# Second cross attention of a six-layer decoder: steps of three key tiles in place of two, on one Trainium2 core

## The chip, the cores and the metric

The kernel is one program on one core of a Trainium2 chip. The metric is the device time of one execution in microseconds (us). Engines are named TensorE (PE in the rows, its weight loads PEld), VectorE (DVE), ScalarE (ACT), GpSimd (POOL) and SyncE (SP, which here only issues DMAs).

## The reference

Six residual layers over 1024 tokens of width 128, each followed by a layer norm without gains. The fifth is the one that is changed: cross attention to 6404 context rows, 16 heads of width 64, softmax without a mask.

```python
def _L1_xattn_ref(x, context, Wq, Wk, Wv, Wo, bo):      # H = 16, DH = 64, SCALE = DH ** -0.5
    q = (x @ Wq).reshape(b, n, H, DH)                    # n = 1024
    k = (context @ Wk * SCALE).reshape(b, m, H, DH)      # m = 6404
    v = (context @ Wv).reshape(b, m, H, DH)
    attn = softmax(einsum('bihd,bjhd->bhij', q, k))
    out = einsum('bhij,bjhd->bihd', attn, v).reshape(b, n, H * DH)
    return out @ Wo + bo

x = _layernorm(x + _L1_xattn_ref(x, ctx_1024, ...))      # fifth of six
```

## The kernel before

`cross_attention_stage` runs the heads one after another. The 6404 keys are 51 tiles of 128 rows (the last has 4) and 13 chunks of 512 (the last has 260). While head e is attended, the queries, keys and, for two heads at a time, values of the next one are projected between its steps, so every step of a head is a mix of two heads' work. The engines' orders are all written out by hand from one list, `Part.steps`, and are tied together by semaphores; `run` plays the parts: `first` (projections for head 0), `head_0`, then a loop of 7 times `odd` and `even`, then `head_15` and `ending`. Only `odd`, `even` and `head_0` project for a next head; only `odd` and `even` have everything.

A step of a head scores two key tiles (`pairs[j]`), four score pairs of 512 tokens each: `score` (L1178, L1179) multiplies split keys by split queries in two matmuls into one of three banks of `sc`; ScalarE's `weights` (L1270) takes the exponential into `p_full`, a ring of 6 tiles; GpSimd adds the tiles up in `p_sum` (L1320, the last tile L1325); and TensorE's `weigh` (L1165) multiplies the tiles of the step before by the values into `acc`. A tile of the ring is free when TensorE has weighed it and GpSimd has added it. Around this stand items, each of which takes one of two slots of two banks of `ring` in turn, and waits until the item two before it has been read out:

- Q, once a head: the next head's queries (L1115), copied by ScalarE (L1235), remainder by VectorE (L1353).
- K, 13 a head: a chunk of the next head's keys (L1120). ScalarE copies the upper 64 partitions to `k_up` (L1241), the lower 64 to `k_hl` (L1243) and later those again to `k_h1` (L1292); VectorE subtracts `k_up` from the slot's upper half (L1358) after the second copy.
- M, 52 a head: four a chunk, products of two token tiles with the chunk in the two halves of the array at once (L1137, L1139), reduced to maxima by VectorE (L1361).
- T: the maxima, gathered (L1385), transposed (L1144) and written into a row of the split queries (L1366), which the next head's first score waits for.
- U: the sums of the head before over partitions (L1150); VectorE takes the reciprocal (L1369) and multiplies ScalarE's copy of `acc` by it (L1382).
- Y: the output projection of the head before (L1157), added to `y` by VectorE (L1372).
- V, four tiles of values (L1129), copied by ScalarE (L1252); 11 groups in an `odd` head and 3 in an `even` one.

An item stands in a step at one of three places: `pre` (on TensorE after the third score pair), `mid` (between the last score and the weighing) or `post` (after the weighing). Before the change K stands in every second step, V in the steps between, two M after the weighing in most steps and one in the middle in seven steps, U after the weighing of step 4 and Y of step 6.

Of the kernel before, what the change touches and what calls it, by code (L numbers as in the profile page):

```python
# [17 lines left out]
NTOK = T // P  # L18
# [861 lines left out]
def cross_attention_stage(nc, A, g):  # L880
# [14 lines left out]
    pairs = [range(j, min(j + 2, NT)) for j in range(0, NT, 2)]  # L895
    NJ = len(pairs)
# [5 lines left out]
    RING = 6  # L902

    class Part:


        def __init__(self, sums, fills, ends, values):
            steps = [[[], [], []] for _ in range(NJ if sums else NCH + 3)]
            pre, mid, post = range(3)
            if ends:  # L910
                steps[4 if sums else 1][post] += [("U", 0, 0)]
            if fills and sums:
                steps[0][pre] += [("Q", 0, 0)]
                for n, c in enumerate(order):
                    steps[n if c >= OWN else 2 * c + 2][pre] += [("K", c, 0)]
                maxima = [("M", c, m) for c in order for m in range(NTOK // 2)]
                for j in range(1, NJ - 1):
                    here = {4: 1, 6: 1}.get(j, 2) if j <= 6 else -(-len(maxima) // (NJ - 1 - j))
                    for k in range(here):
                        steps[j][mid if j == 4 or k >= 2 else post] += [maxima.pop(0)]  # L920
                assert not maxima
                steps[NJ - 1][post] += [("T", 0, 0)]
            if ends:
                steps[6 if sums else 4][post] += [("Y", 0, 0)]
            if fills and sums:
                where = {item: (j, k) for j, step in enumerate(steps) for k, items in enumerate(step) for item in items}
                for n, c in enumerate(order):
                    assert where["K", c, 0] < where["M", c, 0]
                    assert n + 3 >= NCH or where["M", c, NTOK // 2 - 1] < where["K", order[n + 3], 0]
            elif fills:  # L930
                steps[0][pre] += [("Q", 0, 0)]
                for n, c in enumerate(order):
                    steps[n + 1][pre] += [("K", c, 0)]
                    steps[n + 2][mid] += [("M", c, m) for m in range(NTOK // 2)]
                steps[NCH + 2][mid] += [("T", 0, 0)]
            for v in values:
                at_step = min(v + 3, NCH + 1) if not sums else 2 * v + 3 if v < V_EARLY else 2 * (v - V_EARLY) + 5
# [28 lines left out]
    with ExitStack() as ctx:  # L966
# [25 lines left out]
                 "ring_free", "hi_done", "copy_done", "v_done", "top_done", "s_ps", "exp_done", "sum_done",  # L992
# [7 lines left out]
        class Where:  # L1000
# [10 lines left out]
            def buffer(self, t):  # L1011

                return (self.e * NT + t) % RING
# [87 lines left out]
        def _(pe):  # L1101
            def body(at_):
# [3 lines left out]
                def item(l, kind, c, t):  # L1106
                    slot, last_in = place_of(at_, l), before(part, l)
                    if last_in >= 0 and not part.freed[last_in]:
                        pe.wait_ge(S["v_done"], at_.filled_through(last_in))
                    elif last_in >= 0 or part is not first:  # L1110
                        pe.wait_ge(S["ring_free"], at_.free_through(last_in))
                    if kind == "Q":
# [47 lines left out]
                def weigh(t, e, before):  # L1160

                    lo, size = tiles[t]
                    pe.wait_ge(S["exp_done"], at_.heads(2 * NT, 2 * (before + t + 1)))
                    for h in range(2):
                        last = pe.matmul(acc[h * GROUP:(h + 1) * GROUP, :], v[0:size, t, e * GROUP:(e + 1) * GROUP],  # L1165
                                         p_full[0:size, (e * NT + t) % RING, cols(h)], start=(t == 0),
                                         stop=(t == NT - 1), skip_group_check=True)
                    last.then_inc(S["pv_done"], 1)
# [13 lines left out]
                for j, (pre, mid, post) in enumerate(part.steps):  # L1182
                    scores = [2 * t + h for t in pairs[j] for h in range(2)] if part.sums else []
# [18 lines left out]
                    if j == 0 and part.ends:  # L1202
                        for t in pairs[-1]:
                            weigh(t, prev, -NT)
                    if part.sums and j >= 1:
# [5 lines left out]
                        if part is even and groups[V_EARLY][0] in pairs[j - 1]:  # L1211
                            pe.wait_ge(S["v_done"], at(at_.i, NV, 2 * NV))
                        for t in pairs[j - 1]:
# [8 lines left out]
        def _(act):  # L1222
            def body(at_):
# [4 lines left out]
                def fill(l, kind, c, t):  # L1228
# [8 lines left out]
                    elif kind == "K":  # L1237
# [4 lines left out]
                                       ACT.Copy)  # L1242
# [13 lines left out]
                def weights(t):  # L1256

                    size = tiles[t][1]
                    if t >= RING or part is not head_0:
                        act.wait_ge(S["pv_done"], at_.heads(NT, t - RING + 1))  # L1260
                        if t >= RING:
                            act.wait_ge(S["sum_done"], at_.heads(N_SUM, max(1, t - RING)))
                        elif t == RING - 1:
                            act.wait_ge(S["fold_done"], at_.heads(1, 0))
                        else:
                            act.wait_ge(S["sum_done"], at_.heads(N_SUM, t - RING + 2))
                    for h in range(2):
                        n = 2 * t + h
                        act.wait_ge(S["s_ps"], at_.heads(2 * NT, n + 1))
                        act.activation(p_full[0:size, at_.buffer(t), cols(h)], sc[0:size, n % 3, :], ACT.Exp,  # L1270
                                       scale=GROUP ** -0.5).then_inc(S["exp_done"], 1)

                for j, (pre, _, _) in enumerate(part.steps):
                    copies = []
                    if part.sums:
                        for it in pre:
                            if it[1] == "Q":
                                fill(*it)
                        weights(pairs[j][0])
                    for it in pre:  # L1280
                        if it[1] != "Q" or not part.sums:
                            fill(*it)
                    if part.sums:
                        for t in pairs[j][1:]:
                            weights(t)
# [45 lines left out]
        def _(dve):  # L1331
# [5 lines left out]
            def body(at_):  # L1337
# [3 lines left out]
                for step in part_.steps:  # L1341
                    for l, kind, c, t in [it for items in step for it in items]:
# [3 lines left out]
                        if kind in "QK":  # L1346
                            hi += 1
                            dve.wait_ge(S["hi_done"], at_.heads(NCH + 1, NCH + 1 + hi))
# [1176 lines left out]
```

## Time and profile before

| | |
|---|---|
| median of 3 runs | 4589.14 us (4583.35 to 4604.32) |
| the profiled execution | 4601.56 us, span 4599.8 us |
| mean granted clock of TensorE | 0.949 of full speed |
| this stage's instructions | 2113 to 4490 us of the span |
| one turn of the loop (two heads) | about 286 us |

The span runs from the first to the last instruction of the profiled execution. Times in the rows are from its start. TensorE's matmuls are pipelined: the spacing of their starts is what they cost, and their printed durations overlap.

### The profile page before, as it was taken

How to read it: one execution, taken by the hardware profiler on the slowest of the kernel's cores; microseconds unless marked ns; L12 is line 12 of the kernel's file. 1: busy time of each engine (PE TensorE's matmuls, PEld its weight loads, DVE VectorE, ACT ScalarE, POOL GpSimd, SP SyncE). 2: the span in 40 equal slices, each digit the busy share in tenths (PEclk: the TensorE clock that was granted, in tenths of full speed). 3: DMA queues.
4: the chain of work that ended last, by engine and by line, in shares of the span. 5: the costliest groups of instructions: out<-in, count | busy, mean ns of one | idle time of the engine just before them, and what ended most of it. 6: DMA issues, size and time to landing. Idle time of an engine off the chain costs nothing. (4 is left out here: it accounts for less than half of the span.)

```text
span 4599.8 us, 69819 instructions
## 1 busy us (share of the span) xinstructions
PE 4145.5 (90%) x22142; PEld 2171.4 (47%) x22142; DVE 2855.1 (62%) x3533; ACT 2434.1 (53%) x4394; POOL 2890.9 (63%) x1636
## 2 busy tenths in 40 slices
PE   6999598989889896997999999999999999999973
PEld 2333365655556563333445454454544545444431
DVE  4888586877868694885554555555555555555406
ACT  1466375655657572463555555555555555555530
POOL 0000486777768681001788888888888888878870
PEclk8899799999999997898999999999999999999986
DMA  0000100000000000001000000000000000000000
GB/s 17 3 3 2 38 6 21 6 21 19 7 25 1 24 1 10 1 1 33 2 3 2 3 2 3 3 3 3 1 3 3 3 3 1 3 3 1 1 0 10
DMA packets 19991, 34.43 MB, mean 7 GB/s; under 512 B 3884, under 2 KB 12717, under 8 KB 19518
## 3 DMA queue, kind: packets, MB, share of 16 engines
q1 hardware_dynamic: 19646, 29.98, 2.1%
q8 instruction: 199, 3.26, 0.3%
q14 instruction: 146, 1.20, 0.1%
HBM read 29.44 MB, written 0.52 MB: 7 GB/s over the span
## 5 line engine op out<-in xcount | busy, mean ns | idle before, releaser
L1320 POOL TENSOR_TENSOR xat_p_sum<-xat_p_sum,xat_p_full 128x1024 f32<-128x1024 f32 x768 | 1836.3, 2391 | 227.2 <-ACT xat_p_full L1270 189.4
L1361 DVE TENSOR_REDUCE xat_part<-xat_ring 128x2 f32<-128x1024 f32 (+1 forms) x815 | 933.8, 1181 | 550.4 <-PE xat_ring L1139 547.5
L1270 ACT ACTIVATE xat_p_full<-xat_sc 128x512 f32<-128x512 f32 (+1 forms) x1632 | 870.4, 594 | 727.2 <-PE xat_sc L1179 691.0
L1165 PE MATMUL xat_acc<-xat_p_full,xat_v 128*64 128x512 f32 (+1 forms) x3264 | 792.0, 605 | 0.0
L1178 PE MATMUL xat_sc<-xat_q_hh,xat_k_hl 128*128 128x512 f32 (+1 forms) x1632 | 777.0, 476 | 15.2 <-ACT xat_p_full L1270 13.6
L1179 PE MATMUL xat_sc<-xat_q_lm,xat_k_h 128*128 128x512 f32 (+1 forms) x1632 | 645.5, 396 | 0.0
L1178 PEld LDWEIGHTS xat_sc<-xat_q_hh,xat_k_hl 128*128 128x128 f32 (+1 forms) x1632 | 303.4, 186 | 302.2 <-issue 156.4
L2052 POOL TENSOR_TENSOR loc_weights_n<-loc_probs,loc_rinv 128x512 f32<-128x512 f32 (+1 forms) x384 | 346.4, 923 | 155.4 <-DVE loc_rinv L2201 155.4
L1165 PEld LDWEIGHTS xat_acc<-xat_p_full,xat_v 128*64 128x64 f32 (+1 forms) x3264 | 197.1, 136 | 368.5 <-issue 289.8
L1179 PEld LDWEIGHTS xat_sc<-xat_q_lm,xat_k_h 128*128 128x128 f32 (+1 forms) x1632 | 305.3, 187 | 83.0 <-issue 45.4
L1358 DVE TENSOR_TENSOR xat_k_hl<-xat_ring,xat_k_up 64x512 fp32r<-64x512 f32 (+1 forms) x195 | 131.5, 674 | 341.6 <-ACT xat_k_hl L1243 341.6
L1137 PE MATMUL xat_ring<-xat_k_hl,xat_q_hh 64*128 64x512 f32 (+1 forms) x815 | 320.3, 450 | 17.9 <-DVE xat_part L1361 15.4
L2034 POOL TENSOR_TENSOR loc_sind<-loc_qk,loc_tab 128x512 f32<-128x512 f32 x192 | 241.6, 1280 | 131.4 <-DVE loc_squares L2113 85.5
L1139 PE MATMUL xat_ring<-xat_k_up,xat_q_hh 64*128 64x512 f32 (+1 forms) x815 | 321.6, 452 | 0.0
L834 DVE TENSOR_REDUCE L_xattn_top<-L_xattn_ring 128x1 f32<-128x512 f32 x434 | 274.6, 682 | 39.4 <-PE L_xattn_ring L620 38.3
L1137 PEld LDWEIGHTS xat_ring<-xat_k_hl,xat_q_hh 64*128 64x128 f32 x815 | 129.4, 185 | 357.0 <-issue 194.2
L729 ACT ACTIVATE L_xattn_p<-L_xattn_sc 128x1024 f32<-128x1024 f32 x196 | 193.9, 1024 | 129.6 <-PE L_xattn_sc L658 128.3
L766 POOL TENSOR_TENSOR L_xattn_o<-L_xattn_o,L_xattn_factor 128x144 f32<-128x144 f32 x24 | 10.7, 446 | 369.7 <-DVE L_xattn_o_new L846 369.7
L2024 POOL TENSOR_TENSOR loc_cosd<-loc_cosd,loc_sind 128x1024 f32<-128x1024 f32 x96 | 234.7, 2445 | 4.4 <-POOL loc_sind L2034 0.3
L1686 PE MATMUL loc_pr<-loc_w_hi,loc_xs_hi 128*128 128x512 f32 x288 | 132.1, 459 | 67.7 <-DVE loc_cosd L2107 35.4
L1120 PE MATMUL xat_ring<-xat_ctxT,xat_w_qk 128*128 128x512 f32 (+1 forms) x390 | 192.5, 575 | 0.0
L2197 DVE TENSOR_REDUCE loc_rsum<-loc_probs 128x4 f32<-128x640 f32 x192 | 156.0, 813 | 43.4 <-ACT loc_probs L1955 43.2
(419 smaller groups left out, 7091.8 us busy)
## 6 DMA issues: line engine op xcount, KB each, us to landing
loc_w_part<-in_L_ffn_w SPq DMA_DIRECT2D x18, 512.0 KB, 3.6
loc_w_o<-in_L_ffn_wo SPq DMA_DIRECT2D x6, 512.0 KB, 3.6
xat_ctxT<-in_ctxT SPq DMA_DIRECT2D x12, 256.0 KB, 2.7
xat_w_qk<-in_L_xattn_wqk SPq DMA_DIRECT2D x16, 128.0 KB, 2.0
loc_w<-in_L_ffn_w SPq DMA_DIRECT2D x6, 341.0 KB, 2.9
loc_w<-in_L_ffn_w SPq DMA_DIRECT2D x6, 192.0 KB, 2.4
L_xattn_keys<-in_ctxT SPq DMA_DIRECT2D x4, 256.0 KB
loc_rope<-in_rope SPq DMA_DIRECT2D x1, 1024.0 KB
```

The lines of the kernel that those rows point to most:

```text
L834: ins = dve.tensor_reduce(top[:, n % 2, t, r:r + 1], got, AX.X, ALU.max)
L1137: pe.matmul(slot[:, 0, 0:width], q_hh[0:GROUP, nxt, 2 * t * P:(2 * t + 1) * P], k_hl[0:GROUP, lo:lo + width], start=True, stop=True)
L1139: last = pe.matmul(slot[:, 1, 0:width], q_hh[GROUP:P, nxt, (2 * t + 1) * P:(2 * t + 2) * P], k_up[GROUP:P, n % 3, 0:width], start=True, st ...
L1165: last = pe.matmul(acc[h * GROUP:(h + 1) * GROUP, :], v[0:size, t, e * GROUP:(e + 1) * GROUP], p_full[0:size, (e * NT + t) % RING, cols(h) ...
L1178: pe.matmul(to, k_hl[:, lo:lo + size], q_hh[:, e, cols(h)], start=True, stop=False)
L1179: pe.matmul(to, k_h1[:, lo:lo + size], q_lm[:, e, cols(h)], start=False, stop=True)\
L1270: act.activation(p_full[0:size, at_.buffer(t), cols(h)], sc[0:size, n % 3, :], ACT.Exp, scale=GROUP ** -0.5).then_inc(S["exp_done"], 1)
L1320: pool.tensor_tensor(p_sum[:, e, :], first_in, p_full[:, at_.buffer(t), :], ALU.add)\
L1361: ins = dve.tensor_reduce(part[:, 2 * t:2 * t + 2, c], slot[:, :, 0:chunks[c][1]], AX.X, ALU.max)
L2024: pool.tensor_tensor(cosd[:, w, :], cosd[:, w, :], sind[:, w, :], ALU.add)\
L2034: last = pool.tensor_tensor(x4(sind[:, w, :])[:, :, a, :], x4(qk[:, w, :])[:, :, 1 - a, :], tb, ALU.mult)
L2052: last = pool.tensor_tensor(to, probs[:, n % 4, :, first:first + width], rinv[:, n % 4, :].unsqueeze(2).to_broadcast([P, 4, width]), ALU.mult)
```

## The change

A step takes three key tiles (six score pairs) in place of two, so a head has 17 steps in place of 26, and the ring `p_full` has 9 tiles in place of 6, counted from each head's start. K stands in steps 0 to 5, 7 to 9, 11 to 13 and 15; each chunk's four M stand in the step after it, two in the middle and two after the weighing (those of the last chunk after the weighing of step 15 and in the middle of step 16). U moves to step 7 and Y to step 11, both without M. V stands in the same steps as K in odd heads, and in steps 6, 10 and 11 in even ones. ScalarE signals the first copy of a key chunk by itself, and VectorE's subtraction waits for that one; an item that takes over a key's slot waits for the second copy as well. The ScalarE order within a step is three exponentials, the copies, three exponentials.

```diff
-    pairs = [range(j, min(j + 2, NT)) for j in range(0, NT, 2)]
+    triples = [range(j, min(j + 3, NT)) for j in range(0, NT, 3)]
...
-    RING = 6
+    RING = 9
...
+            keys_at = dict(zip(order, (0, 1, 2, 3, 4, 5, 7, 8, 9, 11, 12, 13, 15)))
             if ends:
-                steps[4 if sums else 1][post] += [("U", 0, 0)]
+                steps[7 if sums else 1][post] += [("U", 0, 0)]
             if fills and sums:
                 steps[0][pre] += [("Q", 0, 0)]
-                for n, c in enumerate(order):
-                    steps[n if c >= OWN else 2 * c + 2][pre] += [("K", c, 0)]
-                maxima = [("M", c, m) for c in order for m in range(NTOK // 2)]
-                for j in range(1, NJ - 1):
-                    here = {4: 1, 6: 1}.get(j, 2) if j <= 6 else -(-len(maxima) // (NJ - 1 - j))
-                    for k in range(here):
-                        steps[j][mid if j == 4 or k >= 2 else post] += [maxima.pop(0)]
-                assert not maxima
+                for c, j in keys_at.items():
+                    steps[j][pre] += [("K", c, 0)]
+                    places = ((j, post), (j + 1, mid)) if c == order[-1] else ((j + 1, mid), (j + 1, post))
+                    for n, (at_step, k) in enumerate(places):
+                        steps[at_step][k] += [("M", c, 2 * n + m) for m in range(2)]
                 steps[NJ - 1][post] += [("T", 0, 0)]
             if ends:
-                steps[6 if sums else 4][post] += [("Y", 0, 0)]
+                steps[11 if sums else 4][post] += [("Y", 0, 0)]
...
-                at_step = min(v + 3, NCH + 1) if not sums else 2 * v + 3 if v < V_EARLY else 2 * (v - V_EARLY) + 5
+                if not sums:
+                    at_step = min(v + 3, NCH + 1)
+                else:
+                    at_step = (PER * v + PER - 1) // 3 + 2 if v < V_EARLY else (6, 10, 11)[v - V_EARLY]
...
-                return (self.e * NT + t) % RING
+                return t % RING
...
+                        if last_in >= 0 and part.kinds[last_in] == "K":
+                            upper = sum(k in "QK" for k in part.kinds[:last_in + 1])
+                            pe.wait_ge(S["hi_done"], at_.heads(NCH + 1, NCH + 1 + upper))
...
                         act.activation(k_up[GROUP:P, order.index(c) % 3, 0:width], slot[GROUP:P, 0, 0:width],
-                                       ACT.Copy)
+                                       ACT.Copy).then_inc(S["up_done"], 1)
...
+                def buffer_free(t):
+
+                    if t >= RING:
                         act.wait_ge(S["pv_done"], at_.heads(NT, t - RING + 1))
+                        act.wait_ge(S["sum_done"], at_.heads(N_SUM, max(1, t - RING)))
+                    elif part is not head_0:
+                        held = NT - 1 - (NT - 1 - t) % RING
+                        act.wait_ge(S["pv_done"], at_.heads(NT, held - NT + 1))
+                        if held == NT - 1:
                             act.wait_ge(S["fold_done"], at_.heads(1, 0))
                         else:
+                            act.wait_ge(S["sum_done"], at_.heads(N_SUM, held - N_SUM))
...
+                    for n in scores[:3]:
+                        weights(n)
                     for it in pre:
+                        if it[1] != "Q" or not scores:
+                            fill(*it)
+                    for n in scores[3:]:
+                        weights(n)
...
-                        if kind in "QK":
+                        if kind == "Q":
+                            dve.wait_ge(S["hi_done"], at_.heads(NCH + 1, NCH + 2))
+                        elif kind == "K":
                             hi += 1
-                            dve.wait_ge(S["hi_done"], at_.heads(NCH + 1, NCH + 1 + hi))
+                            dve.wait_ge(S["up_done"], at_.heads(NCH, NCH + hi))
```

## Rows read from the trace of the kernel before

**Rows 1.** Part 1 of the page: busy time, share, instructions of each engine.

```profile
PE 4145.5 (90%) x22142; PEld 2171.4 (47%) x22142; DVE 2855.1 (62%) x3533; ACT 2434.1 (53%) x4394; POOL 2890.9 (63%) x1636
```

**Rows 2.** Windows: two middle heads, then the last head; busy time and instructions.

```profile
2764.10:3050.00 285.90, 283.07 (x1242) 139.82 (x1242) 155.41 (x144) 159.13 (x302) 240.58 (x101) 1.00 0.01 3
4330.00:4470.00 140.00, 113.58 (x449) 49.64 (x448) 13.07 (x8) 55.82 (x106) 123.15 (x52) 0.95 0.00 0
```

**Rows 3.** Timeline of GpSimd, end of the last head (start, length, line, count).

```profile
4389.15 72.93 POOL L1320 TENSOR_TENSOR xat_p_sum<-xat_p_sum,xat_p_full 128x1024 f32<-128x1024 f32 x29
```

**Rows 4.** Timeline of TensorE: one key projection; then two steps of an even head.

```profile
3001.78 1.02 PE L1120 MATMUL xat_ring<-xat_ctxT,xat_w_qk 128*128 128x512 f32 x2
...
4299.58 0.50 PE L1178 MATMUL xat_sc<-xat_q_hh,xat_k_hl 128*128 128x512 f32 x1
...
4301.66 1.94 PE L1165 MATMUL xat_acc<-xat_p_full,xat_v 128*64 128x512 f32 x8
4303.53 0.50 PE L1137 MATMUL xat_ring<-xat_k_hl,xat_q_hh 64*128 64x512 f32 x1
...
4304.19 0.50 PE L1178 MATMUL xat_sc<-xat_q_hh,xat_k_hl 128*128 128x512 f32 x1
...
4305.69 1.02 PE L1120 MATMUL xat_ring<-xat_ctxT,xat_w_qk 128*128 128x512 f32 x2
...
4309.64 0.50 PE L1178 MATMUL xat_sc<-xat_q_hh,xat_k_hl 128*128 128x512 f32 x1
```

**Rows 5.** Timeline of TensorE: the first scores of two steps of the last head.

```profile
4338.37 0.51 PE L1178 MATMUL xat_sc<-xat_q_hh,xat_k_hl 128*128 128x512 f32 x1
...
4342.41 0.50 PE L1178 MATMUL xat_sc<-xat_q_hh,xat_k_hl 128*128 128x512 f32 x1
```

**Rows 6.** Timeline of TensorE: fourth score of step 1; then step 10's maxima.

```profile
2916.12 0.50 PE L1178 MATMUL xat_sc<-xat_q_hh,xat_k_hl 128*128 128x512 f32 x1 [0.23 <-ACT xat_p_full L1270]
...
2968.36 0.49 PE L1137 MATMUL xat_ring<-xat_k_hl,xat_q_hh 64*128 64x512 f32 x1
...
2968.79 1.94 PE L1165 MATMUL xat_acc<-xat_p_full,xat_v 128*64 128x512 f32 x8
2970.65 0.49 PE L1137 MATMUL xat_ring<-xat_k_hl,xat_q_hh 64*128 64x512 f32 x1
...
2971.31 0.49 PE L1137 MATMUL xat_ring<-xat_k_hl,xat_q_hh 64*128 64x512 f32 x1 [0.15 <-DVE xat_part L1361]
...
2971.73 0.50 PE L1178 MATMUL xat_sc<-xat_q_hh,xat_k_hl 128*128 128x512 f32 x1
```

**Rows 7.** Timeline of VectorE: an ordinary step with a key; step 10.

```profile
2969.95 3.60 DVE L1361 TENSOR_REDUCE xat_part<-xat_ring 128x2 f32<-128x1024 f32 x3
...
3000.16 2.36 DVE L1361 TENSOR_REDUCE xat_part<-xat_ring 128x2 f32<-128x1024 f32 x2 [3.13 <-PE xat_ring L1139]
3004.06 0.69 DVE L1358 TENSOR_TENSOR xat_k_hl<-xat_ring,xat_k_up 64x512 fp32r<-64x512 f32 x1 [1.54 <-ACT xat_k_hl L1243]
```

**Rows 8.** Timeline of ScalarE: the first copy of the same key chunk.

```profile
3002.83 0.59 ACT L1241 ACTIVATE xat_k_up<-xat_ring 64x512 fp32r<-64x512 f32 x1 [0.70 <-PE xat_ring L1120]
```

**Rows 9.** Timelines of TensorE, VectorE and GpSimd around the reciprocal of one head.

```profile
2934.99 1.03 PE L1150 MATMUL xat_ring<-xat_p_sum,xat_ones 128*64 128x512 f32 x4
...
2936.07 3.36 DVE L1369 RECIPROCAL xat_inv<-xat_ring 128x512 f32<-128x512 f32 x1 [0.87 <-PE xat_ring L1150]
2939.56 1.34 DVE L1382 TENSOR_TENSOR xat_o<-xat_o_raw,xat_inv 128x512 f32<-128x512 f32 x1
2941.20 1.83 DVE L1361 TENSOR_REDUCE xat_part<-xat_ring 128x2 f32<-128x520 f32 x2 [0.31 <-PE xat_ring L1139]
...
2937.97 5.21 POOL L1320 TENSOR_TENSOR xat_p_sum<-xat_p_sum,xat_p_full 128x1024 f32<-128x1024 f32 x2 [0.71 <-ACT xat_p_full L1270]
```

**Rows 10.** The product's line by itself: duration min/median/max in ns.

```profile
L1382 DVE TENSOR_TENSOR xat_o<-xat_o_raw,xat_inv x16: 692/1390/2566, 2368.4 to 4470.1; 128x512 f32<-128x512 f32 x16
```

**Rows 11.** Groups of VectorE in the preamble, 2112 to 2200 us.

```profile
L1358 DVE TENSOR_TENSOR xat_k_hl<-xat_sc,xat_k_up 64x512 fp32r<-64x512 f32 (+1 forms) x13 | 8.8, 674 | 6.1 <-ACT xat_k_hl L1243 5.9
```

More of the change, by code:

```diff
@@ L894, in cross_attention_stage @@
     order = [*range(OWN, NCH), *range(OWN)]
-    pairs = [range(j, min(j + 2, NT)) for j in range(0, NT, 2)]
-    NJ = len(pairs)
+    triples = [range(j, min(j + 3, NT)) for j in range(0, NT, 3)]
+    NJ = len(triples)
     groups = [range(PER * c, PER * c + PER) for c in range(NT // PER)]
@@ L991, in cross_attention_stage @@
         names = ("consts", "set_up", "pool_set", "w_even", "w_odd", "wv_loaded", "wo_even", "wo_odd", "ctx_loaded", "ring_ps",
-                 "ring_free", "hi_done", "copy_done", "v_done", "top_done", "s_ps", "exp_done", "sum_done",
+                 "ring_free", "hi_done", "up_done", "copy_done", "v_done", "top_done", "s_ps", "exp_done", "sum_done",
                  "fold_done", "pv_done", "acc_free", "inv_done", "o_done", "y_sum")
@@ L1165, in weigh @@
                         last = pe.matmul(acc[h * GROUP:(h + 1) * GROUP, :], v[0:size, t, e * GROUP:(e + 1) * GROUP],
-                                         p_full[0:size, (e * NT + t) % RING, cols(h)], start=(t == 0),
+                                         p_full[0:size, at_.buffer(t), cols(h)], start=(t == 0),
                                          stop=(t == NT - 1), skip_group_check=True)
@@ L1182, in body @@
                 for j, (pre, mid, post) in enumerate(part.steps):
-                    scores = [2 * t + h for t in pairs[j] for h in range(2)] if part.sums else []
+                    scores = [2 * t + h for t in triples[j] for h in range(2)] if part.sums else []
                     for it in pre:
@@ L1202, in body @@
                     if j == 0 and part.ends:
-                        for t in pairs[-1]:
+                        for t in triples[-1]:
                             weigh(t, prev, -NT)
@@ L1210, in body @@
                                        if part is not head_15 else (LOOPS + 1) * NV)
-                        if part is even and groups[V_EARLY][0] in pairs[j - 1]:
+                        if part is even and groups[V_EARLY][0] in triples[j - 1]:
                             pe.wait_ge(S["v_done"], at(at_.i, NV, 2 * NV))
-                        for t in pairs[j - 1]:
+                        for t in triples[j - 1]:
                             weigh(t, e, 0)
@@ L1254, in fill @@
                            .then_inc(S["v_done"], 1)
-                def weights(t):
-                    size = tiles[t][1]
-                    if t >= RING or part is not head_0:
+                def buffer_free(t):
+                    if t >= RING:
                         act.wait_ge(S["pv_done"], at_.heads(NT, t - RING + 1))
-                        if t >= RING:
-                            act.wait_ge(S["sum_done"], at_.heads(N_SUM, max(1, t - RING)))
-                        elif t == RING - 1:
+                        act.wait_ge(S["sum_done"], at_.heads(N_SUM, max(1, t - RING)))
[3 more added lines that the diff above has]
+                        if held == NT - 1:
@@ L1264, in weights @@
                             act.wait_ge(S["fold_done"], at_.heads(1, 0))
                         else:
[L1266 to L1271, printed above, removed]
+                            act.wait_ge(S["sum_done"], at_.heads(N_SUM, held - N_SUM))
@@ L1273, in body, with weights @@
+                def weights(n):
+                    t, h = divmod(n, 2)
+                    size = tiles[t][1]
+                    if h == 0:
+                        buffer_free(t)
+                    act.wait_ge(S["s_ps"], at_.heads(2 * NT, n + 1))
+                    act.activation(p_full[0:size, at_.buffer(t), cols(h)], sc[0:size, n % 3, :], ACT.Exp,
+                                   scale=GROUP ** -0.5).then_inc(S["exp_done"], 1)
                 for j, (pre, _, _) in enumerate(part.steps):
@@ L1274, in body @@
                     copies = []
[L1275 to L1279, printed above, removed]
+                    scores = [2 * t + h for t in triples[j] for h in range(2)] if part.sums else []
                     for it in pre:
-                        if it[1] != "Q" or not part.sums:
+                        if it[1] == "Q" and scores:
                             fill(*it)
-                    if part.sums:
-                        for t in pairs[j][1:]:
-                            weights(t)
+                    for n in scores[:3]:
+                        weights(n)
@@ L1286, in body @@
+                    for it in pre:
+                        if it[1] != "Q" or not scores:
+                            fill(*it)
+                    for n in scores[3:]:
+                        weights(n)
                     if part.ends and j == 0:
```

## The prediction, made before the change was run

> **What bounds the kernel now.** I read the page first. TensorE is busy 90% of the span, every other engine at most 63% [rows 1]; the chain of waits at its end names the last stage only, so it says nothing of the stage that is changed. The windows come next: over two middle heads of this stage TensorE is busy 283.07 of 285.90 us, GpSimd 240.58, ScalarE 159.13, VectorE 155.41 [rows 2]. So in the 14 heads of the loop TensorE sets the time, and a wait that some other engine loses is worth nothing unless TensorE stands behind it. The last head is another case: there TensorE has 113.58 of 140 us and GpSimd's adds run back to back, 29 of them in 72.93 us [rows 2, 3].
>
> Then TensorE's timeline, from which all prices come. A step without key or value projection runs from 4299.58 to 4304.19, 4.61 us; one with a key projection to 4309.64, 5.45 us [rows 4]. Eight weighing matmuls take 1.87 us (4301.66 to 4303.53), 0.233 each. Six score matmuls, which would be 1.40 at that pace, take 1.50 (4304.19 to 4305.69), and eight with the turn to the weighing take 2.08 instead of 1.87: each change between groups of another tile shape (scores 128x128, weighing 128x64, maxima 64x128) costs 0.10. Two maxima after the weighing take 0.66, 0.33 each, and the way into them is in that. A key projection adds 0.84. In the last head, which has neither keys nor maxima, a step takes 4.04 [rows 5]. Nothing of these steps is idle: what the change can save on TensorE is switches and waits, not work.
>
> **The change, part by part.**
>
> *Three tiles a step.* A head has 51 key tiles: 26 steps become 17. Score and weighing matmuls stay the same in number. Each step has two switches (into the weighing, back to the scores), 0.20 us: 9 steps less are -1.8 us a head.
>
> *Maxima in the middle.* A maximum between scores and weighing stands between two other shapes. It runs from 2968.36 to 2968.79, 0.43 us instead of 0.33 [rows 6]: one switch more. Before, 7 steps of a head have one there; after, 13 steps have two each. 6 switches more: +0.6.
>
> *Waits of the maxima.* In the same step the two maxima after the weighing take 1.08 us (2970.65 to 2971.73) and not 0.66 [rows 6]: VectorE has its first reduction behind the key subtraction and runs three in 3.60 us [rows 7], 1.20 each, so the second maximum finds its buffer taken. By the schedule this comes in the three steps with a key projection and a maximum in the middle (8, 10, 12), at 0.42 or a little less: 1.2 us. After, 2.8 us of weighing lie between the pairs. With the first score of a step at 0, the key projection starts at 1.50 and ScalarE's first copy 1.05 later, as it does now (3001.78 and 3002.83 [rows 4, 8]); it ends at 3.14. The subtraction, 0.69, now starts right there and not behind the second copy: it ends at 3.86 [rows 7]. The maxima start at 3.85 and 4.18 (1.50, 0.84, three scores 1.40, switch 0.10), the second needs the key's buffer: free with 0.2 us to spare. Reductions end at 5.6 and 6.8, the next pair starts at 7.4. So -1.2, and no new wait in these steps. In odd heads value and key projection share a step and all maxima come some 0.9 later (a value projection has as many columns as a key projection, 0.84), with more room; the value projection wants the buffer of the last maximum at 2.36, and it is free at about 2.34 (two reductions end 2.36 after 3000.16, which is 0.12 ahead of that step's first score [rows 7]): nothing, at worst 0.2 in 8 steps.
>
> *Step 1.* The fourth score waits for ScalarE now (0.23 idle and a late start, about 0.4 in all [rows 6]), which does the copy of the sums first. With twelve weighings in step 0 ScalarE is nearly level: -0.3 to -0.4, and 0.1 for the projection that no maximum precedes. I take -0.4.
>
> These give -1.8 + 0.6 - 1.2 - 0.4 = -2.8 us a head.
>
> *The reciprocal, step 7.* This is the part that I expect to bite. The sums are multiplied at the end of step 7 and take about 0.95 (four matmuls at the weighing's pace); VectorE's reciprocal starts 1.08 after their start (2934.99 to 2936.07), takes 3.36, and the product follows at 2939.56 [rows 9]. In step 8 that is: reciprocal 0.12 to 3.48, product from 3.61. Now VectorE is through with it before the next maxima come: it is idle for 0.31 ahead of 2941.20 [rows 9]. After, step 8 has its own key subtraction queued behind the product on VectorE, and maxima in the middle. The product takes 0.69 in the one case without GpSimd's adds and 1.39 as a median, at most 2.57 [rows 10]; beside it an add is stretched, two take 5.21 [rows 9]. It seems to wait for the running add. GpSimd's add of step 8 starts when its first tile is ready, about 1.85, and lasts 2.4, so the product should end at 4.8 (1.2 long). Key subtraction to 5.5, release 0.1: in even heads the second maximum, due at 4.18, starts at 5.62: 1.44 lost. In odd heads the value projection needs the buffer of the sums: 3.48 + 0.1 against 2.36, 1.22 lost, and the maxima are then late enough. Mean 1.33. Bounds: product 0.69, then 0.95 and 1.22, mean 1.1; product 2.57, then 2.8 and 2.4, mean 2.6.
>
> The trace has the product at 1.39 us beside adds and 0.69 without [rows 10]. The Trainium skill (SBUF — State Buffer, Who interferes with whom) says that a VectorE instruction with two SBUF inputs and a GpSimd instruction that reads SBUF exclude each other for whole instructions; by that the product could last a whole add plus itself, 2.4 + 0.69 = 3.1 us, an estimate, and the loss of some 3 us would eat the -2.8 whole (4588); by the rows' median it stays near 1.3.
>
> *The output projection, step 11.* Its VectorE work is one add of 1024 columns, about the 1.2 of a reduction [rows 7]; the next value or first maximum comes later than that. Nothing; if the cover is gone, as in step 8, up to 1.
>
> *Subtraction beside the second copy.* In the preamble of this stage VectorE is busy nearly throughout and waits 5.9 us for the second copies before 13 subtractions [rows 11]. The wait falls by up to 0.6 each. Bounds 0 and -5.9; I take -3. Both engines then read one PSUM bank at once, ScalarE partitions 0 to 63, VectorE 64 to 127; no row shows that. If they took turns, the subtraction would start 1.23 after the first copy does, as now [rows 7, 8], 0.6 later, 0.4 past its cover in some 8 steps of 8 heads: +25. The Trainium skill (PSUM — Partial Sum Buffer, PSUM bank collisions raise a hardware error) has reads of different 32-partition quadrants of a bank running together cleanly; by that it costs nothing, and the trace of before cannot say, since there the subtraction follows the copy.
>
> *The ring of 9 buffers.* At a head's start tile 5 waits for the last add of the head before, now in step 1, some 11 us after the head's first score (about 7 for step 0, then first copy and exponentials), while that add follows weights that are out before the head ends. Nothing. GpSimd needs 50 adds of 72.93/29 = 2.51, 126 us a head, against 283/2 = 141: not the bound, and in the last head the bound either way: there 0.
>
> **Sum.** 14 loop heads at -2.8 + 1.33 = -1.5: -21. Head 0 has no sums and no late ScalarE copy: -1.8 + 0.6 - 1.2 = -2.4. Preamble -3. Together -26. The profiled execution took 4601.6 us (span 4599.8 and 1.8 around it) and would become 4575; it lies 12 above the median of the runs, and I take the difference to the median: 4589 - 26 = **4563**. With the bounds of reciprocal and preamble: 4557 to 4581.
>
> **Rivals.** 0.5% of the time, 23 us, is about what runs of this kernel tell from no change; the forecast lies just beyond it.
>
> 1. *The reciprocal is hidden too* (chance 0.20). For it: now it costs nothing, as maxima come late enough. Against: the order of VectorE's queue. It needs a product that is over, and the subtraction ahead of it or behind it done, by 4.1 in step 8. Then 14 x -2.8 - 2.4 - 3 = -45: 4544.
> 2. *Saved switches return as short waits* (0.15): the value projection late by 0.2 in 8 steps of 7 odd heads (+11), or the bank read by turns (+25). Between 4574 and 4590: no change that can be told.
> 3. *The product waits for nearly a whole add* (0.10): as in the row's maximum of 2.57 [rows 10]. The loss is 2.6 a head and not 1.33, +18: 4581. It depends on where GpSimd's add stands when the reciprocal ends; the three tiles of a step put it at 4.25, but a GpSimd that lags by a tile shifts that. The Trainium skill's rule on VectorE and GpSimd, named above, makes this worse, not better.
> 4. *Slower: the wait of the three steps comes back* (0.10). If the first middle maximum's reduction isn't over when the pair after the weighing starts, each of 13 steps in 15 heads pays the 0.42 that three steps pay now [rows 6]: +82, 4645. It has 1.7 us of cover; it decides against the change when VectorE runs later than that in most steps. The gain is eaten at 0.14 a step, slower by 0.5% from 0.25.
>
> The forecast keeps 0.45; of that two thirds fall beyond 0.5%. Faster 0.30 + 0.20 = 0.50; no change 0.15 + 0.15 + 0.10 = 0.40; slower 0.10. The range 4542 to 4592 holds all but the last.
>
> **What would show it.** TensorE's steps with a key: 8.06 us for three tiles (1.50 + 0.84 + 1.50 + 0.76 + 2.80 + 0.66), with a value 8.95. The step after the reciprocal 1.2 to 1.5 longer, the idle time before a maximum or the value projection put down to VectorE. The subtraction starting while the second copy runs, still 0.69. Two heads 283 us and not 286. Wrong would be: middle maxima that wait in ordinary steps, GpSimd's adds without gaps through a loop head, or a step 8 like its neighbours.

## The result, and the profile after

The changed kernel takes 4538.67 us (median of 4 runs, 4533.87 to 4551.62) against 4590.16 for the kernel before (4 runs): a ratio of 0.9888 [0.9856, 0.992], some 51 us faster. The forecast was 26 us faster, and the time lies 3 us below its range. Part 1 of the page after:

```profile
PE 4087.4 (90%) x22142; PEld 2186.6 (48%) x22142; DVE 2850.3 (63%) x3533; ACT 2408.6 (53%) x4394; POOL 2890.8 (64%) x1636
```

TensorE has as many instructions as before and is busy 58 us less [rows 1]; the other engines hardly change. The profiled run took 4551.62 us, 49.9 less than the one before. Where they come from is read off the query projection, 4 matmuls ahead of each head, in the views of its line in the kernel before, then after (duration min/median/max in ns, first and last start):

```profile
L1115 PE MATMUL xat_ring<-all_xT,xat_w_qk x64: 592/592/1223, 2115.0 to 4197.6; 128*128 128x512 f32 x64
```

```profile
L1119 PE MATMUL xat_ring<-all_xT,xat_w_qk x64: 592/593/1221, 2118.7 to 4151.1; 128*128 128x512 f32 x64
```

From the first to the last it was 2082.6 us and is 2032.4: 50.2 less, in the preamble, head 0 and 13 heads of the loop. By the starts of the matmuls in the two timelines the preamble gives 2.46, head 0 gives 7.29, and 13 loop heads 40.48, which is 3.1 each (143.0 to 139.9) where 1.5 was forecast. From there to the stage's last output projection another 3.4 are saved, and the stages ahead of this one took 3.7 longer in the execution after, so that 49.9 are left of the whole. The windows of two middle heads, with those of two stretches that are needed below (columns: length; busy time and instructions of PE, PEld, DVE, ACT, POOL; granted clock; DMA share; GB/s):

```profile
2472.98:2752.80 279.82, 275.33 (x1236) 141.12 (x1235) 153.24 (x142) 155.08 (x300) 238.92 (x101) 0.99 0.01 3
...
2541.64:2546.07 4.43, 4.43 (x16) 1.18 (x14) 1.83 (x2) 0.00 (x0) 3.29 (x2) 0.61 0.00 0
...
3381.04:3383.77 2.73, 2.73 (x15) 0.78 (x14) 1.83 (x2) 0.00 (x0) 2.65 (x2) 1.00 0.00 0
```

279.82 and not 285.90 [rows 2]. TensorE is still the bound, but 4.5 us of the two heads are idle now, and were 2.8. What stands behind the idle time is seen in the groups of TensorE's instructions over the whole stage (the maxima, then the values):

```profile
L1141 PE MATMUL xat_ring<-xat_k_hl,xat_q_hh 64*128 64x512 f32 (+1 forms) x815 | 297.8, 441 | 21.3 <-DVE xat_k_hl L1370 10.3 <-DVE xat_part L1373 10.1 <-DMA xat_ctxT<-in_ctxT 0.9
L1133 PE MATMUL xat_ring<-xat_w_v,xat_ctxT 128*128 128x128 f32 x714 | 98.3, 279 | 7.0 <-DVE xat_inv L1381 7.0
```

The 10.3 behind the key subtraction and the 7.0 behind the reciprocal are new. They are the forecast wait in step 8. In an even head on TensorE (scores, second maximum of the middle pair, weighing, next maxima):

```profile
2535.39 0.51 PE L1182 MATMUL xat_sc<-xat_q_hh,xat_k_hl 128*128 128x512 f32 x1
...
2541.21 0.49 PE L1141 MATMUL xat_ring<-xat_k_hl,xat_q_hh 64*128 64x512 f32 x1 [1.47 <-DVE xat_k_hl L1370]
...
2541.64 4.49 PE L1169 MATMUL xat_acc<-xat_p_full,xat_v 128*64 128x512 f32 x12
...
2546.07 0.49 PE L1141 MATMUL xat_ring<-xat_k_hl,xat_q_hh 64*128 64x512 f32 x1
```

and the same stretch on VectorE:

```profile
2535.51 3.36 DVE L1381 RECIPROCAL xat_inv<-xat_ring 128x512 f32<-128x512 f32 x1 [3.66 <-PE xat_ring L1154]
2538.90 1.46 DVE L1394 TENSOR_TENSOR xat_o<-xat_o_raw,xat_inv 128x512 f32<-128x512 f32 x1
2540.39 0.69 DVE L1370 TENSOR_TENSOR xat_k_hl<-xat_ring,xat_k_up 64x512 fp32r<-64x512 f32 x1
2541.11 2.36 DVE L1373 TENSOR_REDUCE xat_part<-xat_ring 128x2 f32<-128x1024 f32 x2
```

Reciprocal, product and subtraction run end to end, as the prediction had them queued, and the second maximum starts 5.82 us after the step's first score (forecast 5.62). In an odd head it is the value projection that waits, for the reciprocal (step from 2396.41 to 2406.48):

```profile
2396.41 0.51 PE L1182 MATMUL xat_sc<-xat_q_hh,xat_k_hl 128*128 128x512 f32 x1
...
2399.93 1.16 PE L1133 MATMUL xat_ring<-xat_w_v,xat_ctxT 128*128 128x128 f32 x8 [1.01 <-DVE xat_inv L1381]
...
2406.48 0.50 PE L1182 MATMUL xat_sc<-xat_q_hh,xat_k_hl 128*128 128x512 f32 x1
```

An ordinary key step after, on TensorE, the counterpart of [rows 4, 6]:

```profile
2578.13 0.50 PE L1182 MATMUL xat_sc<-xat_q_hh,xat_k_hl 128*128 128x512 f32 x1
...
2579.62 1.02 PE L1124 MATMUL xat_ring<-xat_ctxT,xat_w_qk 128*128 128x512 f32 x2
...
2581.97 0.50 PE L1141 MATMUL xat_ring<-xat_k_hl,xat_q_hh 64*128 64x512 f32 x1
...
2582.64 2.80 PE L1169 MATMUL xat_acc<-xat_p_full,xat_v 128*64 128x512 f32 x12
2585.36 0.50 PE L1141 MATMUL xat_ring<-xat_k_hl,xat_q_hh 64*128 64x512 f32 x1
...
2586.02 0.50 PE L1182 MATMUL xat_sc<-xat_q_hh,xat_k_hl 128*128 128x512 f32 x1
```

It takes 7.89 us, not 8.06: the middle pair is 0.67 (forecast 0.76) and the weighing 2.72 (forecast 2.80). Both differences are small, and both come 13 to 16 times a head. In the same step VectorE's subtraction (it answers to [rows 7]) and ScalarE's second copy start together at 2581.30:

```profile
2581.30 0.69 DVE L1370 TENSOR_TENSOR xat_k_hl<-xat_ring,xat_k_up 64x512 fp32r<-64x512 f32 x1 [0.94 <-ACT xat_k_up L1245]
```

```profile
2581.30 0.59 ACT L1247 ACTIVATE xat_k_hl<-xat_ring 64x512 fp32r<-64x512 f32 x1
```

In the preamble, the group of 13 subtractions waits 2.0 us for ScalarE and not 5.9 [rows 11]:

```profile
L1370 DVE TENSOR_TENSOR xat_k_hl<-xat_sc,xat_k_up 64x512 fp32r<-64x512 f32 (+1 forms) x13 | 8.8, 674 | 2.4 <-ACT xat_k_up L1245 2.0
```

### The profile page after: what moved, and what is told of

Same layout as the page of the kernel before. It is cut to its first block and busy times, and to the rows that moved or that the text cites. A ratio compares the mean times of both kernels' runs of the same rounds, so it can differ in the third digit from the quotient of the medians.

```text
span 4549.8 us, 70001 instructions
## 1 busy us (share of the span) xinstructions
PE 4087.4 (90%) x22142; PEld 2186.6 (48%) x22142; DVE 2850.3 (63%) x3533; ACT 2408.6 (53%) x4394; POOL 2890.8 (64%) x1636
## 5 line engine op out<-in xcount | busy, mean ns | idle before, releaser
L1280 ACT ACTIVATE xat_p_full<-xat_sc 128x512 f32<-128x512 f32 (+1 forms) x1632 | 845.9, 596 | 797.3 <-PE xat_sc L1183 774.4
L1169 PE MATMUL xat_acc<-xat_p_full,xat_v 128*64 128x512 f32 (+1 forms) x3264 | 769.3, 606 | 0.0
L1182 PE MATMUL xat_sc<-xat_q_hh,xat_k_hl 128*128 128x512 f32 (+1 forms) x1632 | 732.8, 449 | 8.4 <-ACT xat_p_full L1280 7.0
L1169 PEld LDWEIGHTS xat_acc<-xat_p_full,xat_v 128*64 128x64 f32 (+1 forms) x3264 | 210.2, 137 | 409.7 <-issue 271.5
L1141 PE MATMUL xat_ring<-xat_k_hl,xat_q_hh 64*128 64x512 f32 (+1 forms) x815 | 297.8, 441 | 21.3 <-DVE xat_k_hl L1370 10.3
L1143 PE MATMUL xat_ring<-xat_k_up,xat_q_hh 64*128 64x512 f32 (+1 forms) x815 | 298.0, 442 | 0.0
```

The costliest lines, as they stand in the source:

```text
L1141: pe.matmul(slot[:, 0, 0:width], q_hh[0:GROUP, nxt, 2 * t * P:(2 * t + 1) * P], k_hl[0:GROUP, lo:lo + width], start=True, stop=True)
L1143: last = pe.matmul(slot[:, 1, 0:width], q_hh[GROUP:P, nxt, (2 * t + 1) * P:(2 * t + 2) * P], k_up[GROUP:P, n % 3, 0:width], start=True, st ...
L1182: pe.matmul(to, k_hl[:, lo:lo + size], q_hh[:, e, cols(h)], start=True, stop=False)
```

## The experiments

Seven kernels ran. Ratios are to the kernel before on the same chip. It took 4594.46 us beside four of them, and 4599.43 beside the three that were built last ("the same steps, but behind the maxima", "maxima in pairs" and "one weighing run more").

**Reciprocal earlier by one weighing.** The sums are multiplied ahead of the weighing of step 7, not behind it, so VectorE starts 2.7 us sooner in the step.

```diff
-                steps[7 if sums else 1][post] += [("U", 0, 0)]
+                steps[7 if sums else 1][mid if sums else post] += [("U", 0, 0)]
```

> The changed kernel with the sums U of step 7 multiplied between the scores and the weighing and not after the weighing. Theory A (the gain is larger than forecast because the steps' fixed cost was mis-sized; the reciprocal's wait is as large as forecast and still paid): the reciprocal and product are over by 2.5 us into step 8, the waits of step 8 (1.24 us in odd heads, 1.74 in even ones) go, and with them the half-clock stretches that follow three of the even ones (1.7 us each): 7 x 1.24 + 7 x 1.74 + 5 = 26 us less than the changed kernel, about 4513. Rival B (the five microseconds of VectorE's work only move to another wait): no difference, 4539.

Measured 4508.66 us, 0.9813 [0.9793, 0.9832]; against the changed kernel's 0.9888 about 34 us less (28 of them can be followed in the two traces of the stage). The wait is gone. TensorE over the steps 7 and 8 of an even head (sums, weighing, step 8's maxima):

```profile
2521.20 1.08 PE L1154 MATMUL xat_ring<-xat_p_sum,xat_ones 128*64 128x512 f32 x4
2522.11 2.74 PE L1169 MATMUL xat_acc<-xat_p_full,xat_v 128*64 128x512 f32 x12
...
2528.64 0.49 PE L1141 MATMUL xat_ring<-xat_k_hl,xat_q_hh 64*128 64x512 f32 x1
...
2529.31 2.80 PE L1169 MATMUL xat_acc<-xat_p_full,xat_v 128*64 128x512 f32 x12
```

The middle pair takes 0.67 and waits for nothing; the product is over at 2527.27, before the key subtraction's turn at 2527.98. In the group of the maxima no idle time is left behind the subtraction:

```profile
L1141 PE MATMUL xat_ring<-xat_k_hl,xat_q_hh 64*128 64x512 f32 (+1 forms) x815 | 294.5, 439 | 12.4 <-DVE xat_part L1373 12.4
```

So this wait costs some 34 us: without it the change is worth 86 us and not 51. It is the fastest of all kernels here, faster than before and than the change.

**Reciprocal and output projection in the steps of their old numbers** (4 and 6, which have maxima; a step is three tiles now).

```diff
-                steps[7 if sums else 1][post] += [("U", 0, 0)]
+                steps[4 if sums else 1][post] += [("U", 0, 0)]
...
-                steps[11 if sums else 4][post] += [("Y", 0, 0)]
+                steps[6 if sums else 4][post] += [("Y", 0, 0)]
```

> The changed kernel with U after the weighing of step 4 and Y after that of step 6, both steps with maxima, as the kernel before has them. Theory A: the reciprocal now queues behind two reductions, starts at 1.3 us into step 5 instead of 0.1, and the value projection (odd heads) waits about 2.4 us, the second maximum (even heads) about 2.8, in place of 1.24 and 1.74: 14 x 1.2 = 17 us more than the changed kernel, up to 30 if the longer waits bring more half-clock stretches: 4556 to 4569. Rival C (where the two stand is what made the gain): all of the 51 us lost, 4590. Rival (the place does not matter): 4539.

Measured 4609.75 us, 1.0029 [1.0017, 1.004]; the expectation missed. In the list of items the sums of step 4 now come ahead of that step's last pair of maxima, and its second maximum waits out the reciprocal:

```profile
2367.41 1.03 PE L1154 MATMUL xat_ring<-xat_p_sum,xat_ones 128*64 128x512 f32 x4
2368.37 0.50 PE L1141 MATMUL xat_ring<-xat_k_hl,xat_q_hh 64*128 64x512 f32 x1
...
2371.90 0.79 PE L1141 MATMUL xat_ring<-xat_k_hl,xat_q_hh 64*128 64x512 f32 x1 [3.03 <-DVE xat_inv L1381]
```

**The same steps, but behind the maxima.** To see whether the order was the cause:

```diff
+            if ends and sums:
+                steps[4][post] += [("U", 0, 0)]
...
-                steps[11 if sums else 4][post] += [("Y", 0, 0)]
+                steps[6 if sums else 4][post] += [("Y", 0, 0)]
```

(the first edit stands after the loop that places the maxima).

> e2 mended: U behind the maxima of step 4 and not ahead of them, Y behind those of step 6, in the changed kernel. Theory A: the reciprocal queues behind two reductions, starts about 1.3 us into step 5; the value projection of odd heads waits 2.4, the second maximum of even heads 2.8, in place of 1.24 and 1.74: 14 x 1.2 = 17 us more than the changed kernel and up to 30 with half-clock stretches, so 0.992 to 0.995 of the kernel before. If the placement in e2 itself (the maxima behind the sums) was not the cause of its 1.003, this one is at 1.003 too.

Measured 4575.67 us, 0.9947 [0.9929, 0.9966], as expected: the order alone is worth some 38 us, and steps with maxima are still 27 us worse than the change's steps without. Its groups show why: the wait in step 8's manner is there as before, and sums and output projection now wait for VectorE's reductions as well (the sums' 15.3):

```profile
L1156 PE MATMUL xat_ring<-xat_p_sum,xat_ones 128*64 128x512 f32 x64 | 18.1, 645 | 33.5 <-POOL xat_p_sum L1337 18.2 <-DVE xat_part L1375 15.3
```

**The change without the early subtraction.**

```diff
-                            dve.wait_ge(S["up_done"], at_.heads(NCH, NCH + hi))
+                            dve.wait_ge(S["hi_done"], at_.heads(NCH + 1, NCH + 2 + hi))
```

> The changed kernel with the key subtraction behind the second copy again. Theory A: the subtraction ends 0.6 us later, at about 4.5 in a step, and in even heads and head 0 the second middle maximum, due at 4.2, waits 0.4 us in seven steps; odd heads have their maxima later and lose nothing; the preamble loses its 2.4: 8 x 2.8 + 2.4 = 25 us more than the changed kernel, 4564. Rival D (the early subtraction carries most of the gain): 4580 or more. Rival (off the path): 4539.

Measured 4581.49 us, 0.9963 [0.9948, 0.9977]: 34 us worse than the change, where 25 were expected. The middle pair of an even head's key step waits in its second maximum and takes 1.21 us:

```profile
2503.97 0.50 PE L1141 MATMUL xat_ring<-xat_k_hl,xat_q_hh 64*128 64x512 f32 x1
...
2504.75 0.49 PE L1141 MATMUL xat_ring<-xat_k_hl,xat_q_hh 64*128 64x512 f32 x1 [0.28 <-DVE xat_k_hl L1370]
2505.18 2.79 PE L1169 MATMUL xat_acc<-xat_p_full,xat_v 128*64 128x512 f32 x12
```

**The early subtraction alone, in the kernel before.** The kernel before with the new signal, and the waits that go with it:

```diff
-                                       ACT.Copy)
+                                       ACT.Copy).then_inc(S["up_done"], 1)
...
-                            dve.wait_ge(S["hi_done"], at_.heads(NCH + 1, NCH + 1 + hi))
+                            dve.wait_ge(S["up_done"], at_.heads(NCH, NCH + hi))
```

> The kernel before (steps of two tiles) with the early key subtraction alone: the first copy signals, the subtraction waits for it, and whoever takes the key's slot waits for the second copy too. Theory A: the 0.35 to 0.42 us waits of the second maximum in three steps a head go (1.1 us in 15 heads) and the preamble gains 2.4: 19 us less than the kernel before, 4571. Rival D (the early subtraction carries most of the gain): 4545. Rival (nothing): 4590.

Measured 4571.92 us, 0.9955 [0.9938, 0.9972], as expected. The pair behind the weighing takes 0.67, not the 1.08 of [rows 6], and the single maximum in the middle stays at 0.43:

```profile
2508.49 0.49 PE L1140 MATMUL xat_ring<-xat_k_hl,xat_q_hh 64*128 64x512 f32 x1
...
2508.92 1.94 PE L1168 MATMUL xat_acc<-xat_p_full,xat_v 128*64 128x512 f32 x8
2510.78 0.50 PE L1140 MATMUL xat_ring<-xat_k_hl,xat_q_hh 64*128 64x512 f32 x1
...
2511.45 0.50 PE L1181 MATMUL xat_sc<-xat_q_hh,xat_k_hl 128*128 128x512 f32 x1
```

**Maxima in pairs, in steps of two tiles.** On top of the last kernel:

```diff
-                    here = {4: 1, 6: 1}.get(j, 2) if j <= 6 else -(-len(maxima) // (NJ - 1 - j))
+                    here = 4 if j in (7, 9) else 2
```

> The kernel before (steps of two tiles) with the early key subtraction of e4 and with its maxima in pairs: the seven single maxima in the middle of a head become three pairs (steps 4, 7 and 9), two maxima after the weighing elsewhere. Theory A' (a single maximum in the middle costs 0.43 us, one of a pair 0.33; every step has a fixed cost of 0.29 us on TensorE, not the 0.20 of the forecast): 0.7 us a head less than e4 in 15 heads, 10 us, so 30 less than before; and what then still lies between this kernel and e1 (86 less than before), some 55 us, is the nine steps a head (9 x 0.29 x 15 = 39), the wait in step 1 (6) and ten more. Rival B' (0.20 a step, 0.10 for each step with a maximum in the middle): four switches a head less, 6 us below e4, and only 27 + 6 of the rest explained. Rival (the pairs cost waits on VectorE): slower than e4.

Measured 4608.1 us, 1.0018 [1.0001, 1.0035]: 29 us slower than the single maxima, the rival's side. The steps with the reciprocal's and the output projection's work now hold a pair each, and wait behind VectorE: over the stage the maxima are idle for 10.5 us behind the key subtraction, and the output projection for 16.5 behind the reductions. So as a whole it can't price a pair. One of its steps where nothing waits can: a middle pair takes 0.67 us, less than two single maxima's 0.86.

```profile
2516.74 0.49 PE L1140 MATMUL xat_ring<-xat_k_hl,xat_q_hh 64*128 64x512 f32 x1
...
2517.08 0.39 PE L1140 MATMUL xat_ring<-xat_k_hl,xat_q_hh 64*128 64x512 f32 x1
...
2517.41 1.94 PE L1168 MATMUL xat_acc<-xat_p_full,xat_v 128*64 128x512 f32 x8
```

**One weighing run more per step.** The fastest kernel, with the third tile of a step weighed behind the last maxima (in 13 steps a head):

```diff
-                        for t in triples[j - 1]:
+                        split = 2 if any(it[1] == "M" for it in post) else 3
+                        for t in triples[j - 1][:split]:
                             weigh(t, e, 0)
                     for it in post:
                         item(*it)
+                    if part.sums and j >= 1:
+                        for t in triples[j - 1][split:]:
+                            weigh(t, e, 0)
```

> e1 (U in the middle of step 7) with the twelve weighing matmuls of a step cut in two, eight ahead of the two last maxima and four behind them, in the steps that have maxima there. The work is the same, a step has one run of weighing more. Theory A' (a run of weighing has a fixed part: 1.00 us for 4, 1.87 for 8, 2.73 for 12, so 0.215 each and 0.14 once): the step gains 0.14 for the run, and 0.0 to 0.1 for the turn from the weighing to the scores: 12 steps in 15 heads, 25 to 45 us slower than e1. Rival B' (0.233 a matmul, 0.10 a turn): 18 slower. The last maximum of a step may wait 0.2 for its buffer besides, which the trace would show as idle time.

Measured 4573.23 us, 0.9942 [0.9921, 0.9963], against 0.9813 unsplit: 59 us, more than expected.

```profile
2535.33 1.94 PE L1169 MATMUL xat_acc<-xat_p_full,xat_v 128*64 128x512 f32 x8
2537.19 0.50 PE L1141 MATMUL xat_ring<-xat_k_hl,xat_q_hh 64*128 64x512 f32 x1
...
2537.62 0.50 PE L1141 MATMUL xat_ring<-xat_k_hl,xat_q_hh 64*128 64x512 f32 x1
...
2538.05 1.08 PE L1169 MATMUL xat_acc<-xat_p_full,xat_v 128*64 128x512 f32 x4
2539.06 0.50 PE L1182 MATMUL xat_sc<-xat_q_hh,xat_k_hl 128*128 128x512 f32 x1
```

```profile
2535.20 2.36 DVE L1377 TENSOR_REDUCE xat_part<-xat_ring 128x2 f32<-128x1024 f32 x2 [0.51 <-PE xat_ring L1143]
```

Eight weighings take 1.86 and four 1.01, together 2.87 against 2.72 in one run: 0.15 for the second run. The pair between them takes 0.86 and not 0.66, as the second maximum comes 0.86 us sooner after the middle pair and finds its buffer taken: VectorE's two reductions of that pair end at 2537.56, and it starts at 2537.62. Summed over a loop head the weighing is up by 1.96 us and the maxima by 2.05 (means by the matmuls' starts): half of the 59 us is the extra run, half a maximum's wait.

## Why the prediction was wrong in size

*What held.* TensorE set the time, and switches and waits were what was saved. The wait behind the reciprocal came in step 8, in the place of each parity and with the queue that was written down. In odd heads step 8 takes 10.07 us where a step with key and value takes 8.83: 1.24 (forecast 1.22). In even heads it is 9.63 instead of 7.90, 1.73 (forecast 1.44), the product lasting 1.46 and not 1.2. In four of seven even heads TensorE then ran at a lower clock: the granted clock over the twelve weighings is 0.61 in the window shown (most of it at 1.2 of the 2.4 GHz) and 1.00 in another head after the same idle time, and they take 4.43 and not 2.73 us. That is 1.0 a head in the mean of the even ones, which no term of the prediction held. Over all loop heads the step's wait comes to some 2.0 and not 1.33, and the experiment that removes it gives back as much (139.9 to 137.9 a head).

*What failed is the saving without the wait,* the line -1.8 + 0.6 - 1.2 - 0.4 = -2.8 us a head. The kernel without the wait shows -5.2 (143.02 to 137.86). By the starts of all matmuls of a loop head the scores with their key and value projections give -2.0 (forecast -1.8 and -0.4), the weighing -1.2 (forecast 0), the maxima -1.7 (forecast +0.6 and -1.2) and the rest -0.3 (forecast 0). So two terms make up nearly all of the 2.4.

**"Three tiles a step: -1.8".** The switch into the weighing and back to the scores was counted at 0.10 each, and the weighing itself at 1.87 / 8 = 0.233 a matmul, so that its length seemed the same however it is cut. It has a fixed part. The kernel before already showed it: four weighings of a head's step 0 run from 2773.41 to 2774.42,

```profile
2773.41 1.07 PE L1165 MATMUL xat_acc<-xat_p_full,xat_v 4*64 4x512 f32 x4
2774.42 0.50 PE L1178 MATMUL xat_sc<-xat_q_hh,xat_k_hl 128*128 128x512 f32 x1
```

1.01 us, where half of 1.87 is 0.94 (they are the last tile's, with 4 rows; four with 128 rows take the same 1.01 in the last experiment). With 4, 8 and 12 at 1.01, 1.87 and 2.73 the price is 0.215 a matmul and 0.15 a run. Most of the 0.15 looks like a turn to another shape: where the sums, which are 128x64 as well, follow the weighing (at 2934.99, [rows 9]), eight take 1.76.

```profile
2933.23 1.94 PE L1165 MATMUL xat_acc<-xat_p_full,xat_v 128*64 128x512 f32 x8
```

By that a step has a third turn, out of the weighing, which the prediction had hidden in its 0.233 a matmul. Nine runs fewer are -1.3; the weighing of a loop head went from 47.59 to 46.4, -1.2. The experiment with one run more per step shows the same 0.15 from the other side.

The Trainium skill (TensorEngine Tiling (Array Packing), Key Properties) says that changing the tiling mode drains TensorE, which bears on this: nearly every weighing stands between other shapes. The trace agrees: each such run has a price, 0.15 us beside the 0.10 at the scores, and some 0.1 of it is missing where the shape stays.

**"Maxima in the middle: +0.6".** This has the wrong sign. The 0.43 of a single maximum was read as 0.33 and one switch, and a pair as two maxima and one switch. A pair takes 0.67 in the middle as behind the weighing. So 13 pairs cost nothing extra, and seven single maxima at 0.10 are saved: -0.6 (17.46 to 16.88 a head for all maxima, from the kernel with the early subtraction alone to the change's odd heads). Against +0.6 that is 1.2.

*The waits of the maxima, -1.2,* are confirmed by doing the early subtraction alone: all maxima of a head go from 18.58 to 17.46 us, -1.1. That it costs nothing to read one bank from two engines is shown by the rows above: the subtraction takes 0.69 beside the second copy, as it did behind it. By the rule of the Trainium skill (PSUM — Partial Sum Buffer, PSUM bank collisions raise a hardware error) different quadrants of a bank can be read together; the trace agrees. The early subtraction is worth more in the change (some 34 us, 2.4 a loop head) than in the kernel before (some 21, 1.2 a loop head): in steps of three tiles the middle pair would stand behind a late one in most key steps of an even head. The prediction priced the loss of that cover at 0.4 in 8 steps of 8 heads, 25 us; a pair loses 0.54.

*Head 0* gave 7.3 where 2.4 was forecast. Of the difference of 4.9 the same two terms make 2.5; 1.7 is only moved, since three tiles and not one of a head are weighed in the next one (8 matmuls at 0.215); 0.6 lies in the scores and stays unexplained. *The preamble* gave 2.5 (forecast 3); it takes 82.4 to 84.2 us in the kernels with the early subtraction and 85.3 and 86.1 in the two without. *Step 1 and the output projection* went as forecast in kind: in the groups of the stage the scores' idle time behind ScalarE falls from 13.6 to 7.0 us (0.4 in each of 15 heads), and the output projection has 4.3 us behind VectorE in both kernels.

*Two sums of the prediction* are off by little, and the miss doesn't hang on them: a step with key and value is 8.06 + 0.84 = 8.90 by its own terms (it says 8.95, and 8.83 was measured), and with both upper bounds the time is 4563 + 18 + 3 = 4584 (it says 4581).

*The rivals.* The time lies beside that of the first, "the reciprocal is hidden too" (4544), but only by chance: the wait is there, and hidden it gives 4509. The second, short waits in place of switches, isn't seen in the value projections, whose whole 7.0 us of idle time is behind the reciprocal, and whose groups outside step 8 take at most 0.05 us more than the 0.81 of before. Of the third, the product's line shows a median as before [rows 10], and its one longest case is in the last head, at 4336.7; in the loop it takes 1.31 us in odd heads and 1.46 in even ones:

```profile
L1394 DVE TENSOR_TENSOR xat_o<-xat_o_raw,xat_inv x16: 691/1383/2739, 2400.0 to 4420.2; 128x512 f32<-128x512 f32 x16
```

The fourth, a wait of the pair behind the weighing in every step, isn't there: that pair takes 0.66 in the ordinary step. A wait of that kind comes when the weighing between the pairs is cut from 2.72 to 1.86 us, at 0.2 a pair, and even with it and one run more a step that kernel was not slower than before (0.9942).

*Open:* why the clock falls after the idle 1.47 us in four even heads and not in the other three. And the 38 us between the two orders in step 4 are not taken apart into waits and clock: over 2371.9 to 2378.0 of the slower one, right behind its wait of 3.03, the granted clock is 0.52.

## What to carry to other kernels

Fit a line through runs of different length (4, 8, 12 matmuls) before dividing a run by its count: the intercept, the fixed part of a run, is what a longer step saves, and a kernel's first or last step often holds the second point. Price a wait by finding what is queued on the slow engine, in order, and ask whether its trigger can move by one group: moving four matmuls ahead of a weighing was worth two thirds of what the change had gained (34 of 51 us). When items share two buffers in turn, their order in the list decides as much as the step they stand in.

## What the runs showed of the hardware

A run of 128x64 matmuls of 512 columns between other shapes costs 0.215 us a matmul and 0.15 a run (4, 8 and 12 at 1.01, 1.87 and 2.73). A single pair of half-array matmuls between scores and weighing costs 0.43 us, two such in a row 0.67, not 0.76. These two would lie on a line like the weighing's, 0.24 a pair and 0.19 a run, but no run of another length without waits tests it. The twelve weighings after an idle 1.47 us ran at a granted clock of 0.61 in four even heads and of 1.00 in three, 4.43 against 2.73 us.
